# Narrow heads split from an unpadded projection, first scores freed from the row addition, and doublings and mask products moved and repeated in the stages ahead

**Profiler page.** The page is one execution under the profiler, slowest core; times in us unless marked ns, Lnnn a source line. Parts: engine busy times, 40 slices in busy tenths (PEclk is TensorE's granted clock), DMA queues, the critical chain, the costliest instruction groups (busy, mean ns, idle before and its releaser), DMA issues. The chain is left out here.

```text
span 779.1 us, 19730 instructions; the slowest of 8 cores (774.0 to 779.1 us)
## 1 busy us (share of the span) xinstructions
PE 686.3 (88%) x7753; PEld 482.3 (62%) x7753; DVE 577.2 (74%) x1199; ACT 516.0 (66%) x1156; POOL 401.0 (51%) x524
## 2 busy tenths in 40 slices
PE   6778999999999999999999999766999776999981
PEld 4653677567666765776577568644767554455671
DVE  3657996998799789969995998243669829688267
ACT  3325877787778877777877887555369649477631
POOL 2606874685567557737873685058380076621010
PEclk9998999999999999999999999877899888599995
DMA  8402010114013210601060101030020010500000
GB/s 229 155 15 70 2 50 2 49 40 155 1 49 92 104 46 4 190 5 49 2 192 3 48 27 27 1 109 1 1 89 2 1 71 11 120 17 13 4 6 13
DMA packets 19405, 40.17 MB, mean 52 GB/s; under 512 B 6760, under 2 KB 12904, under 8 KB 17136
## 3 DMA queue, kind: packets, MB, share of 16 engines
q1 hardware_dynamic: 19312, 38.90, 17.2%
HBM read 24.47 MB, written 0.26 MB: 32 GB/s over the span
## 5 line engine op out<-in xcount | busy, mean ns | idle before, releaser
L1032 POOL TENSOR_TENSOR wb_work<-wb_work,wb_tab 128x256 f32<-128x256 f32 x192 | 160.3, 858 | 42.8 <-DVE wb_work L956 42.1
L775 PE MATMUL bank<-wb_w_qkv,wb_ysh 128*128 128x512 f32 x192 | 101.8, 614 | 8.0 <-DVE wb_ysh L1013 4.3
L1037 POOL TENSOR_TENSOR wb_work<-wb_work 128x512 f32<-128x512 f32 x48 | 61.1, 1273 | 61.4 <-DVE wb_work L964 60.6
L1043 POOL TENSOR_TENSOR wb_pr<-wb_pr,wb_den 128x512 f32<-128x512 f32 x48 | 54.2, 1130 | 48.3 <-DVE wb_den L988 48.3
L950 DVE TENSOR_REDUCE wb_ss<-wb_work 128x8 f32<-128x512 f32 x96 | 65.0, 677 | 12.4 <-ACT wb_work L875 12.0
L964 DVE TENSOR_TENSOR wb_work<-wb_work,wb_tab 128x512 f32<-128x512 f32 x96 | 73.2, 763 | 0.4
L875 ACT ACTIVATE wb_work<-bank 128x512 f32<-128x512 f32 x96 | 56.9, 593 | 24.2 <-PE bank L775 23.1
L956 DVE SCALAR_TENSOR_TENSOR wb_work<-wb_rn,bank 128x512 f32<-128x512 f32 x96 | 65.5, 682 | 9.0 <-ACT wb_rn L882 6.8
L781 PE MATMUL bank<-ident,wb_work 128*128 128x128 f32 x384 | 60.1, 279 | 1.7 <-DVE wb_work L969 1.5
L913 ACT ACTIVATE wb_pt<-bank 64x512 f32<-64x512 f32 x96 | 56.4, 588 | 6.8 <-PE bank L818 6.2
L810 PEld LDWEIGHTS bank<-wb_kt,wb_qt 64*32 64x32 f32 x3072 | 45.1, 107 | 19.8 <-ACT wb_kt L890 9.6
(11 more groups left out here) (453 smaller groups left out, 1673.1 us busy)
## 6 DMA issues: line engine op xcount, KB each, us to landing
wb_w_qkv<-in_L_ffn_Wqkv SPq DMA_DIRECT2D x6, 1536.0 KB, 9.0
wb_vs<-wb_v SPq DMA_DIRECT2D x12, 768.0 KB, 5.2
wb_w_o<-in_wb_wo SPq DMA_DIRECT2D x6, 512.0 KB, 9.6
sk_operands<-sk_PQ SPq DMA_DIRECT2D x4, 512.0 KB, 7.5
wb_w<-in_L_ffn_W SPq DMA_DIRECT2D x6, 341.0 KB, 9.7
wb_vs<-wb_v SPq DMA_DIRECT2D x12, 128.0 KB, 5.9
wb_w<-in_wb_w SPq DMA_DIRECT2D x6, 192.0 KB, 9.5
nh_k_heads<-nh_k SPq DMA_DIRECT2D x56, 16.0 KB, 1.8
```

The lines of the kernel that those rows point to most:

```text
L775: e.matmul(self.B[n % 2][:, :], self.ysh[:, 128 * t:128 * t + 128], w.w_qkv[:, l % 2, f:f + 512], start=True, stop=True).then_inc(self.qk. ...
L1032: a = e.tensor_tensor(rb[:, :, o:o + 32], hat[:, :, s:s + 32], tab[:, l % 2, 2 * j + 1, t:t + 1, o:o + 32].to_broadcast([128, 8, 32]), ALU ...
L1037: e.tensor_tensor(ra, ra, rb, ALU.add).then_inc(self.rotated[0].sem, 1)
```

**Timings so far.**

- median of 3 runs: 786.52 us (780.87 to 797.23)
- profiled execution, its own time: 780.9 us
- span of its slowest core (7): 779.1 us
- mean granted clock, core 7: 0.944
- busy: TensorE, VectorE, ScalarE, GpSimd: 88%, 74%, 66%, 51%

**Reference program.**

```python
xn = (x - mu) / jnp.sqrt(var + 1e-05) * ln_g + ln_b
q = (xn @ wq).reshape(B, S, H, hd)       # H = 32, hd = 4; k and v alike
att = jnp.einsum('bqhd,bkhd->bhqk', q, k) / np.float32(np.sqrt(hd))
p = jax.nn.softmax(att, axis=-1)
o = jnp.einsum('bhqk,bkhd->bqhd', p, v).reshape(B, S, D) @ wo + x
h = gelu(o_tokens @ w1 + b1); y = h @ w2 + b2
```

**Patch.** It has four parts.

1. **Splitting of the narrow heads.** The weights `w_qk` are no longer padded: one product each for all queries and all keys of a stream. The three pieces of that small result are made first (ScalarE, VectorE, ScalarE, VectorE), and eight groups of six 16-bit products with matrices of zeros and ones (`copies16`, 1.5 MB) copy each piece to its six places. VectorE evicts the queries, ScalarE the keys (adding the ones).
2. **Ring and banks.** The ring has four key places. The rows of maxima go to `B[1]` and wait for the exponential that last read it; the first pass waits only for the maximum before it. The beats of the stage are new: the second pass now stands further behind the first, and at the end one stream's rise (`up`) stands ahead of the other's output product.
3. **Convolution kernel.** Doublings k = 0, 1 are done in the tiled stage, k = 2, 3 and the four transfers in the differential stage; products and copies stand at the start of the narrow stage, and the 16 ordering transfers go half ahead of the first keys, half ahead of the fifth chunk's.
4. **Differential loop.** Ahead of each head's transposes the mask product is done two more times, into the bank that the transposes then overwrite, and the wait for the difference comes behind it.

```diff
-                    e.wait_ge(*self.dif_done.of(0, h))
...
+                    for _ in range(WARMING):          # WARMING = 2
+                        e.matmul(self.B[2][:, 0:W], ident16[:, :], mask16[:, :], start=True, stop=True)
+                    e.wait_ge(*self.dif_done.of(0, h))
                     for t in range(3):
                         m = e.transpose(self.B[2][:, 128 * t:128 * t + 128], self.dif[:, h % 2, 128 * t:128 * t + 128], g.ident[:, :])
...
         @block.sync                                   # differential stage
             g.load_next(e)
+            g.kernel.move_powers(e)
         @block.gpsimd
-            for k in (0, 1, 2):
-                for _ in g.kernel.double(e, k):
+            for _ in g.kernel.last_powers(e):         # now k = 2, 3
...
-        RING = 3
+        RING = 4
+        SPREAD_BANKS = (1, 2, 3, 0, 1, 2, 3, 1)
...
+                yield self.at("project")
+                e.wait_ge(*self.affine.of(0))
+                for x in range(2):
+                    m = e.matmul(self.B[0][:, T * x:T * x + T], w_qk[:, x, :], self.xn[:, :], start=True, stop=True)
+                m.then_inc(self.projected.sem, 1)
                 yield self.at("values")
-                e.wait_ge(*self.rest_done.of(0, 3))
+                e.wait_ge(*g.kernel.copied.of(0, 2 * self.z + 1))
...
+            def spread_pieces(self, e):
+                for i, bank in enumerate(SPREAD_BANKS):
+                    n, x = 2 * (i // 2), i % 2
+                    yield self.at("spread", b["spread_step"] * i)
+                    if i == 0:
+                        e.wait_ge(*self.left_done.of(0, 1))
...
+                    before = [k for k in range(i) if SPREAD_BANKS[k] == bank]
+                    if before:
+                        e.wait_ge(*self.taken(before[-1]))
+                    for c_ in range(2):
+                        for k in range(3):
+                            m = e.matmul(self.B[bank][:, T * c_:T * c_ + T], copies16[:, x, n + c_, k, :], self.pieces[:, k, T * x:T * x + T], start=k == 0, stop=k == 2)
+                    m.then_inc(self.spread.sem, 1)
...
+                if h % 8 == 0:                        # first_pass
+                    e.wait_ge(*self.q_taken.of(0, ck // 2))
                 if h == 0:
-                    e.wait_ge(*self.rest_done.of(0, 2))
-                    e.wait_ge(*self.pieces[0].of(0, 1))
...
+                    e.wait_ge(*self.k_taken.of(0, 1))
+                else:
                     e.wait_ge(*self.max.of(0, h - 1))
-                else:
-                    e.wait_ge(*self.added.of(0, ck - 1))
...
                 e.wait_ge(*self.split.of(0, 3 * ck + 2))   # max_rows, now into B[1]
+                e.wait_ge(*(self.exp.of(0, 4 * ck - 2) if ck else self.k_taken.of(0, NC // 2 - 1)))
...
+            def pieces_on_scalar(self, e):
+                yield self.at("piece0")
+                e.wait_ge(*self.projected.of(0))
+                e.activation(self.pieces[:, 0, :], self.B[0][:, :], ACT.Copy).then_inc(self.piece.sem, 1)
+                yield self.at("piece1")
+                e.wait_ge(*self.left_done.of(0, 0))
+                e.activation(self.pieces[:, 1, :], self.left[:, :], ACT.Copy).then_inc(self.piece.sem, 1)
...
+            def pieces_on_vector(self, e):
+                yield self.at("left")
+                e.wait_ge(*self.piece.of(0, 0))
+                e.tensor_tensor(self.left[:, :], self.B[0][:, :], self.pieces[:, 0, :], ALU.subtract).then_inc(self.left_done.sem, 1)
+                yield self.at("piece2")
+                e.wait_ge(*self.piece.of(0, 1))
+                e.tensor_tensor(self.pieces[:, 2, :], self.left[:, :], self.pieces[:, 1, :], ALU.subtract).then_inc(self.left_done.sem, 1)
...
         @block.sync                                   # narrow stage
             g.load_next(e)
-            for half in (chunks[1:NC // 2], chunks[NC // 2:]):
-                by_beat(s.keys_alone(e, ck) for s in streams for ck in half)
-                if half[0] == 1:
-                    g.kernel.move_powers(e)
-            g.kernel.order(e)
+            g.kernel.order(e, 0)
+            by_beat(s.keys_alone(e, ck) for s in streams for ck in chunks[1:NC // 2])
+            g.kernel.order(e, 1)
+            by_beat(s.keys_alone(e, ck) for s in streams for ck in chunks[NC // 2:])
...
     def first_powers(self, e):                        # tiled stage
-        for k in ():
+        for k in (0, 1):
```

More of the change, by code:

```diff
@@ L1745 @@
 NARROW_BEATS = {
[L1746 to L1750, removed]
+    "lag": 0.8, "kernel": -2.43, "kernel_step": 0.57, "kernel_copy": 4.77, "kernel_copy_step": -32.56, "norm1": -76.44, "norm2": -1.12,
+    "affine": -15.62, "project": 9.05, "values": 11.01, "v": 9.37, "piece0": 8.57, "left": 4.39, "piece1": 12.81, "piece2": 8.05,
+    "spread": 12.45, "spread_step": 0.7, "queries": 12.7, "keys": 15.09, "heads": 15.29, "head": 0.7, "max": 0.3, "split": -39.12,
+    "rows": 1.56, "add": 1.82, "second": 2.25, "exp": 1.1, "av": 0.89, "o_back": 2.12, "o_turn": 2.4, "o": 3.16, "end": 57.09, "ot": 23.86,
+    "wo": 5.78, "h1": 25.68, "up": -72.26, "gelu": 41.06, "down": 43.34, "x1": 41.63,
 }
@@ L1814, in __init__ @@
                 self.affine, self.v_done, self.h1_done, self.x1_done = dve.next(), dve.next(), dve.next(), dve.next()
-                self.first, self.rest_done, self.second, self.third = done("first", 4), done("rest_done", 4), done("second", 4), done("third", 2)
-                self.pieces = done("pieces_0", 2), done("pieces_1", 2)
+                self.piece, self.left_done = done("piece", 2), done("left", 2)
+                self.spread, self.q_taken, self.k_taken = done("spread", NC), done("q_taken", NC // 2), done("k_taken", NC // 2)
                 self.score, self.max = done("score", H3), done("max", H3)
@@ L1823, in at @@
                 return b["lag"] * self.z + b[what] + more
-            def half(self, hf, x, what):
-                return self.at("halves", b["half"] * hf + b["keys"] * x + b[what] + (b["late"] if hf and what == "pieces" else 0))
-            def part(self, hf, x):
-                return (self.q16, self.k16)[x][:, NC // 2 * hf:NC // 2 * hf + NC // 2, :]
-            def rest_of(self, hf, x):
-                return self.left[:, hf, x, :, :]
             def head(self, h):
@@ L1879, in keys_alone @@
             def keys_alone(self, e, ck):
-                yield self.head(4 * (ck - 2)) if ck > 1 else self.at("heads", -8)
+                yield self.head(4 * (ck - 3)) if ck > 1 else self.at("heads", -12)
                 if ck == 1:
                     e.wait_ge(*self.zeroed.of(0))
-                e.wait_ge(*self.pieces[2 * ck // NC].of(0, 1))
+                e.wait_ge(*self.k_taken.of(0, ck // 2))
                 if ck > RING:
@@ L1950, in finish @@
                 e.wait_ge(*self.o_done.of(0, NC - 1))
-                e.wait_ge(*g.kernel.copied.of(0, SEQ + self.z))
                 for t in range(CH):
@@ L2023, in on_scalar @@
             def on_scalar(self, e):
-                return ([self.copies(e)] + [self.pieces_on_scalar(e, hf, x) for hf in range(2) for x in range(2)] + [self.exps(e, h) for h in hs]
+                return ([self.copies(e), self.pieces_on_scalar(e), self.keys_on_scalar(e)] + [self.exps(e, h) for h in hs]
                         + [self.o_copy(e, ck) for ck in chunks] + [self.last_copies(e)])
```

151 lines of the change are left out of this document (59 added, 92 removed).

**Predicted.** TensorE was taken to bound about ten of sixteen differential head items; splitting, a VectorE wait and kernel products cost the narrow stage. 779.1 + 3.0 - 20.3 + 2.5 = 764.3, plus 1.8 around and 2 added: 768 us, range 758 to 779.

**Effect.** The edit saved 2.5% of the run time.

The changed kernel takes **0.975 of the time before, 95% interval 0.972 to 0.979**: faster. The medians of all executions are 773.7 us (six, 762.2 to 789.3) against 785.6 us.

A forecast was written before the change was run, and what follows sets the result against it.

The forecast's parts named there:

- Doublings: price 0: Tiled and differential stages: GpSimd's doublings, k = 0, 1 and k = 2, 3, fit in without lengthening either stage; price 0.
- contention 0 of 7: Differential loop: twelve VectorE difference instructions beside GpSimd could lose 0 to 7 us; the forecast took 0.
- GpSimd blocks VectorE: Rival, differential loop: twelve difference instructions each held up by 0.59 us, +7 us, 775 us in all; chance 0.06.
- Mask products: 4.3, less 1.2 of clock: Differential stage: the added mask products cost 4.3 us of TensorE, a higher clock in the tail returns 1.2; net +3.
- Opening: -10.6: Narrow stage's start: second chunk's first score at 655.4 us instead of 665.98, so -10.6 us.
- Full clock: Narrow stage's opening: TensorE has work from 630 us without gaps above about 1.3 us, so full clock was taken.
- Chunk loop: -8.9: Narrow stage: a chunk takes 7.0 us instead of 7.58; 49.0 us for seven instead of 57.9, so -8.9.
- Drain: -1.7 and +0.9: Narrow stage's end: 9.7 us instead of 11.4 to the last exponential, -1.7; two more waits in the final products, +0.9.
- Slowest core +2.5: Whole kernel: with full clock for all, core 1, 2.5 us behind core 7 after the tiled stage, is last; +2.5.
- Keys: price 0: Narrow stage: SyncE's key transfers land before scores need them, with 2.6 us of cover; price 0.
- What would show it: Signs expected in differential and narrow stages: score 18 us behind affine step, row additions 7.0 apart, differential loop 4 us longer.
- Difference instructions still at .34 and .48: Sign, differential loop: VectorE's difference instructions keep their durations of 0.34 and 0.48 us.

The follow-up runs named there:

- the last experiment: Changed kernel with value products in two halves and both output products ahead of the first rise: narrow stage 98.9 to 100.2 us on seven cores, 102.6 on core 7.

**Why the prediction held, and where it did not.**

The sum was 764.3 us for the slowest core, and core 1 has 764.3; as a time, 768 against 762 to 766. That the sum is met to the tenth is luck: some terms missed and made up for each other, and one was right in size for a reason that did not hold.

- **"Doublings: price 0"** and **"contention 0 of 7"**: this step failed. I took the windowed stage's middle row as a sign that the collision is rare. But GpSimd is busy only 275 of the 419 us of that row, and some of those multiplies ran while it stood still. Here the first two do, and the one at 109.74 stands beside a GpSimd multiply:

```profile
101.86 0.68 DVE L964 TENSOR_TENSOR wb_work<-wb_work,wb_tab 128x512 f32<-128x512 f32 x1
103.19 0.69 DVE L964 TENSOR_TENSOR wb_work<-wb_work,wb_tab 128x512 f32<-128x512 f32 x1
103.95 1.27 POOL L1037 TENSOR_TENSOR wb_work<-wb_work 128x512 f32<-128x512 f32 x1 [2.10 <-DVE wb_work L964]
...
108.47 1.79 POOL L1032 TENSOR_TENSOR wb_work<-wb_work,wb_tab 128x256 f32<-128x256 f32 x2 [0.33 <-DVE wb_work L956]
109.74 1.06 DVE L964 TENSOR_TENSOR wb_work<-wb_work,wb_tab 128x512 f32<-128x512 f32 x1
```

In this loop every step with both operands in SBUF that runs beside GpSimd is held up, on the mean from 481 to 850, 344 to 480 and 221 to 436 ns. The Trainium skill (SBUF — State Buffer, "Who interferes with whom") says just that of such pairs, and the trace agrees with it: the prediction quoted it and argued it away. Cost with the pairs, where the clock holds: 1.5 us. Without them: about 20. The rival "GpSimd blocks VectorE" had the right mechanism with 0.06 and 7 us; half the clock in the loop, which is what the block leads to, was in none of the cases.
- **"Mask products: 4.3, less 1.2 of clock"**: the loop pays 1.9, not 4.3, the tail gives 1.5 back, near the 1.2. A pair takes 0.33 us on TensorE but costs the loop 0.12 (1.9/16), so TensorE had slack in more heads than the six I gave it. Which engine sets the pace there is not shown: in the core 1 row at 602 to 608 above TensorE and VectorE are both busy 5.83 of 6 us. The term for the pairs is +0.5 instead of +3; with the doublings' 1.5 and 0.7 of tail (10.2 us from last step to end on core 7 of the changed kernel, 9.5 with the pairs alone), for which I have no cause, it comes to 2.7 where 3 was forecast. I had seen the pairs as a help to the clock in the tail only, not in the loop.
- **"Opening: -10.6"**: it is 28.65 for 38.7 us from stage start to the second chunk's first score, -10.05. The products stand where they were put (the last ends at 644.1, 12.1 us into the stage; forecast 12.3) and 1.4 us of them is on the path. No run undid the splitting alone, so this term rests on rows and not on an experiment. "Full clock" held from the stage's fourth us on; in the first 4 us cores 1, 3 and 6 stand at 0.50, and they are the ones that take 99.2 us.
- **"Chunk loop: -8.9"**: mis-sized. From that score to the last row addition 51.15 us (660.65 to 711.8) against 57.9: -6.7. The period was right, 6.9 for a forecast of 7.0, and the last one is shorter; what failed is where I began to count. Seven periods run from the first chunk's last row addition (665.56), and as the next scores no longer wait for it, the second chunk's first score now stands 4.9 us ahead of it. The forecast put nothing for that.
- **"Drain: -1.7 and +0.9"**: mis-sized. 18.2 for 22.95 us: -4.75. Seven exponentials start behind the last row addition, where the forecast counted 13, and the last one ends 5.4 us behind it, not 9.7; the streams' last additions are 1.5 us apart (710.33 and 711.80), so the first stream is further on. The two waits in the final products are there (0.52 each), and the order costs 1.2 by the last experiment.
- Narrow stage together: -21.5 on core 7, forecast -20.3.
- **"Slowest core +2.5"**: core 1 it is, 1.9 us behind core 7, but not for the reason given. It left the tiled stage only 0.7 us behind core 7 (566.9 and 566.2), as core 7 itself left it 2.1 us later than before; the other 1.2 is its narrow stage, 99.2 instead of 98.0, beside the low clock at its start, where the forecast had full clock for all. Core 7's delay arose in the windowed stage, which the change does not touch (its end moved from 509.8 to 513.1), so no term of the sum could hold it: this is the luck.
- **"Keys: price 0"** held with four places; with three it would have been 2 to 3 us, so the fourth place is part of the gain.
- **What would show it**: score 18.5 us behind the affine step (18 said), additions 6.9 apart without the 1.07 us wait, products in the normalisation: all seen. "Difference instructions still at .34 and .48": not seen. "The loop 4 us longer on a core whose clock held": 3.5 (37.7 for 34.2), for another reason than given.

Open: why the clock fell early on core 5 in spite of the pairs.

```profile
580.00:588.00 8.00, 7.62 (x52) 4.29 (x52) 7.93 (x23) 6.90 (x31) 7.92 (x12) 1.00 0.00 0
588.00:600.00 12.00, 11.33 (x62) 7.54 (x62) 7.95 (x27) 7.00 (x31) 3.39 (x6) 0.65 0.64 141
```

It fell as the doublings ended, and the stage took 90.1 us. Eight of the profiled executions above have doublings and pairs all through this loop; in two of them one core did this (core 5 here, core 5 with the old chunk loop, 90.1 us both), in the kernel before and the one with the pairs alone none did. So the pairs do not always hold the clock, and this may be a price of moving the doublings that the ratio of 0.975 leaves out. The traces are too few to say how often it strikes.

**What to carry to other kernels.**

Work moved to an idle engine is not free if the engine it runs beside reads two SBUF operands: look at that engine's steps one by one while both run, and at who waits for them. A product that computes nothing is priced by what the clock does without it, not by its own duration: here 20 us against the 1.9 that all pairs cost the loop. A median over a stage shows how often a collision hurts only if both engines run all through that stage. Undo an order of work with its own beats, or it is a third order that is measured.

**What the hardware showed that I had not expected.**

- A granted clock of 0.50 stayed for the rest of a loop, while TensorE was busy 40.00 of 40 us (the kernel without the pairs, 592 to 632 us, all eight cores). The Trainium skill (TensorE: Matmul & The Clock Gate, "Part 1: The HAM clock gate") says that activity releases the lower clock; by these rows, being busy at the lower clock did not bring it back.
- Waits of 0.64 and 0.45 us among otherwise dense products (core 4) stood ahead of that fall, which took all eight cores; that the waits brought it on is argued, not shown. With the pairs in every head seven of eight cores kept 1.00 through the same heads, and all eight did when the kernel ran again, core 0 across a wait of 0.81 us.
- A GpSimd multiply slows even a VectorE step of 128x2 elements, from 221 to 436 ns.
